# A six-layer local-attention network: TensorE's loop over one batch of a tile instead of both

### What is the reference?

```python
for i in range(6):
    x = attn_layer(shift_tokens(x), Wqkv[i], q_scale[i], k_scale[i], Wo[i]) + x
    x = ffn_layer(shift_tokens(x), ln_g[i], ln_b[i], W1[i], b1[i], W2[i], b2[i]) + x

# shift_tokens: the upper 64 channels come from the token before
def attn_layer(x, Wqkv, qs, ksc, Wo):      # 16 heads of 64
    q, k, v = split(x @ Wqkv)
    q, k = l2norm(q) * qs, l2norm(k) * ksc
    q, k = rotated(q, scale), rotated(k, 1 / scale)
    out = local_attention(q, k, v)         # windows of 32 see themselves and the window before
    return out @ Wo

def ffn_layer(x, g, bln, W1, b1, W2, b2):  # 341 hidden
    mu = x.mean(-1, keepdims=True)
    var = ((x - mu) ** 2).mean(-1, keepdims=True)
    xn = (x - mu) / sqrt(var + 1e-05) * g + bln
    a, gate = split(xn @ W1 + b1)
    return a * gelu(gate) @ W2 + b2
```

### What does the change do?

TensorE's loop body becomes one pass, that is one tile of one batch (two units), so its loop runs 96 times and not 48; the other compute engines keep a turn as the loop body, written as two passes. The feed-forward layer is done for each batch, in 256 columns, and the list of jobs is that of a pass. Buffers for queries, keys, the input tile, the attention output and the feed-forward layer hold one batch; the key halos of each batch are kept in small buffers of their own (two more GpSimd copies a unit). The copies that shift the input tile and the attention sum, and the addition of the layer norm's bias, go from VectorE to ScalarE. The output projection goes to the top of TensorE's body, the variance's square on ScalarE stands behind the copies of the transposed probabilities, and Gelu's table is loaded in each pass. The loads of the feed-forward parameters are split in three.

```diff
-def jobs_of_a_turn():
+def jobs_of_a_pass():
 
 
     return [
-        ("q0", 0, (2,), 0), ("q1", 0, (3,), 0), ("h0", None, (0, 1), 2), ("k0", 0, (2,), 0), ("k1", 0, (3,), 0),
-        ("h1", None, (2, 3), 2), ("h2", None, (0, 1), 2), ("nk", 0, (2,), 0), ("nq", 0, (3,), 0), ("wo0", None, (0,), 1),
-        ("q0", 1, (1,), 0), ("q1", 1, (2,), 0), ("out", None, (3,), 2), ("k0", 1, (1,), 0), ("k1", 1, (2,), 0),
-        ("nk", 1, (3,), 0), ("nq", 1, (1,), 0), ("v00", None, (2, 3), 0), ("v01", None, (0, 1), 0),
-        ("q0", 2, (2,), 0), ("q1", 2, (3,), 0), ("k0", 2, (0,), 0), ("k1", 2, (1,), 0),
-        ("wo1", None, (2,), 1), ("nk", 2, (3,), 0), ("nq", 2, (0,), 0), ("mean", None, (1,), 1),
-        ("q0", 3, (2,), 0), ("q1", 3, (3,), 0), ("k0", 3, (0,), 0), ("k1", 3, (1,), 0),
-        ("var", None, (2,), 1), ("nk", 3, (3,), 0), ("nq", 3, (0,), 0), ("v10", None, (2, 3), 0), ("v11", None, (0, 1), 0),
+        ("wo", None, (2,), 2), ("q0", 0, (3,), 0), ("q1", 0, (0,), 0), ("h0", None, (1,), 3), ("k0", 0, (2,), 0), ("k1", 0, (3,), 0),
+        ("h1", None, (0,), 3), ("h2", None, (2,), 3), ("nk", 0, (3,), 0), ("nq", 0, (1,), 0), ("mean", None, (0,), 2),
+        ("q0", 1, (2,), 0), ("q1", 1, (3,), 0), ("out", None, (1,), 3), ("k0", 1, (0,), 0), ("k1", 1, (2,), 0),
+        ("var", None, (3,), 2), ("nk", 1, (1,), 0), ("nq", 1, (0,), 0), ("v0", None, (2, 3), 0), ("v1", None, (0, 1), 0),
...
-        xin = sb("xin", [P, BATCH, TILE])
+        xin = sb("xin", [P, TILE])
...
-        ot = sb("ot", [P, BATCH, 2, 4, TILE])
+        ot = sb("ot", [P, UNITS, 4, TILE])
...
-            def average(t, name):
+            def average(p, name):
 
                 job = (name, None)
-                wait_free(pe, t, job)
+                wait_free(pe, p, job)
                 if name == "mean":
-                    pe.wait_ge(ff_dve, t * 4 + 2)
+                    pe.wait_ge(xf_shifted, p * 2 + 2)
                 else:
-                    pe.wait_ge(ff_act, t * 2 + 1)
-                nc.tensor.matmul(ps_of(job), mean_w[:], xf[:] if name == "mean" else xsq[:],
+                    pe.wait_ge(squares_ready, p + 1)
+                nc.tensor.matmul(ps_of(job)[:, 0:TILE], mean_w[:], xf[:] if name == "mean" else xsq[:],
                                  start=True, stop=True).then_inc(full[bank_of(job)], 1)
...
+            def body(j):
+                if has(j - 2):
+                    wait_alone(pe, wo_in, 16 * ((j - 2) // BOTH) + 16, spare["pe"])
+                    project(j - 2)
...
-                        scores(it, s - 1)
-                    if has(it, s - 2):
-                        turn(it, s - 2)
-                    if s == 0 and has_turn(it, 2):
-                        hidden(it - 2, 1)
-                        hidden(it - 2, 2)
-                    if s == 2 and has_turn(it, 1):
-                        project(it - 1, 1)
-                    if s == 3 and has_turn(it, 1):
-                        average(it - 1, "var")
-                    if has(it, s):
-                        norm_k(it, s)
...
+                    if has(j):
+                        if s == 0:
+                            wait_alone(pe, wqk_in, 32 * (j // BOTH) + 32, spare["pe"])
+                        qk(j, s, 0, 0)
+                        qk(j, s, 0, 1)
+                    if s == 0 and has(j - 3):
+                        wait_alone(pe, w1_in, 16 * ((j - 3) // BOTH) + 16, spare["pe"])
+                        hidden(j - 3, 0)
+                    if s == 1 and has(j - 3):
+                        wait_alone(pe, w2_in, 32 * ((j - 3) // BOTH) + 32, spare["pe"])
+                        hidden_out(j - 3)
+                    if has(j):
+                        qk(j, s, 1, 0)
+                        qk(j, s, 1, 1)
+                    last = before(j, s, 1)
+                    if has(last[0]):
+                        scores(j, *last)
+                    if has(j - 1):
+                        turn(j - 1, s)
+                    if s == 0 and has(j - 3):
+                        hidden(j - 3, 1)
+                        hidden(j - 3, 2)
+                    if s == 1 and has(j - 2):
+                        average(j - 2, "var")
+                    if has(j):
+                        norm_k(j, s)
+                        norm_q(j, s)
+                    if has(j - 1):
+                        weigh(j - 1, s)
+                    if s == 0 and has(j - 2):
+                        average(j - 2, "mean")
+                    if s == 1 and has(j):
+                        wait_alone(pe, wv_in, 16 * (j // BOTH) + 16, spare["pe"])
+                        value(j, 0)
+                        value(j, 1)
...
+            def shift_in(p, b):
+
+                for lower in range(2):
+                    r = slice(64 * lower, 64 * lower + 64)
+                    col = b * ROW + PAD - lower + tile_of(p) * TILE
+                    nc.scalar.copy(xin[r, :], xt[r, bass.ds(col, TILE)]).then_inc(xin_ready, 1)
+
+            def shift_x1(p, b):
+                wait_taken(act, p, ("wo", None))
+                for lower in range(2):
+                    r = slice(64 * lower, 64 * lower + 64)
+                    nc.scalar.copy(xf[r], x1[r, b, 1 - lower:1 - lower + TILE]).then_inc(xf_shifted, 1)
+
+            def move_normed(p):
+
+                act.wait_ge(xn_scaled, p + 1)
+                nc.scalar.activation(xn[:], xsq[:], ACT.Identity, bias=parn[:, LB:LB + 1]).then_inc(xn_ready, 1)
...
+                    if has(last[0]):
+                        invert(*last)
+                    if has(j):
+                        square(j, s, 1, 0)
+                        square(j, s, 1, 1)
+                    if s == 0 and has(j - 2):
+                        shift_x1(j - 2, b)
+                    if s == 0 and has(j - 3):
                         nc.scalar.preload_act_table(ACT.Gelu)
-                        open_gate(it - 2, 0)
-                    if s == 3 and has_turn(it, 1):
-                        square_deviation(it - 1)
-                    if has(it, s - 2):
-                        take_turned(it, s - 2)
-                    if s == 0 and has_turn(it, 2):
-                        open_gate(it - 2, 1)
...
+                    if has(j - 1):
+                        take_turned(j - 1, s)
+                    if s == 0 and has(j - 3):
+                        open_gate(j - 3, 1)
+                        open_gate(j - 3, 2)
+                    if s == 1 and has(j - 2):
+                        square_deviation(j - 2)
+                        log_variance(j - 2)
+                    if has(j):
+                        floor_k(j, s)
+                    if s == 1 and has(j - 2):
+                        invert_deviation(j - 2)
+                    if has(j - 1):
...
+                    if s == 1 and has(j):
+                        values(j, 0)
+                        wait_full(act, j, ("v1", None))
+                        if not (isinstance(j, int) and j + 1 >= PASSES):
+                            shift_in(j + 1, 1 - b)
+                    if s == 1 and has(j - 2):
+                        move_normed(j - 2)
+                    if s == 1 and has(j):
+                        values(j, 1)
+                    if has(last[0]):
...
+            def keep_k(p, s, b):
+                wait_alone(pool, added[1], p * UNITS + s + 1, spare["pool"])
+                nc.gpsimd.tensor_copy(khalo[:, b, s], kr[:, s, :, TILE:]).then_inc(k_kept, 1)
+
+            def keep_inv(p, s, b):
+
+                nc.gpsimd.tensor_copy(ihalo[:, b, s], kinv[:, s, :, TILE:]).then_inc(inv_kept, 1)
+
...
-            def body(it):
+            def body(j, b):
...
+                    last = before(j, s, 1)
+                    if has(j):
+                        if s == 0 and b == 0:
+                            wait_alone(pool, flag_ready, j // BATCH + 1, spare["pool"])
+                        bring_halo(j, s, b)
+                    if has(j - 1):
+                        normalise(j - 1, s)
+                    if has(last[0]):
+                        scale_q(*last)
+                    if has(j):
+                        join(j, s, 0)
+                        join(j, s, 1)
+                        keep_k(j, s, b)
+                    if has(last[0]):
+                        keep_inv(*last, b if s else 1 - b)
...
+            def normed(p):
+
+                wait_taken(dve, p, ("mean", None))
+                dve.wait_ge(rstd_ready, p + 1)
+                wait_alone(dve, norm_in, 16 * (p // BOTH) + 16, spare["dve"])
+                nc.vector.scalar_tensor_tensor(out=xsq[:], in0=xf[:], scalar=parn[:, LG:LG + 1],
+                                               in1=rstd[:], op0=ALU.mult, op1=ALU.mult).then_inc(xn_scaled, 1)
+
...
+                        normed(j - 2)
+                    if has(j):
+                        turn_norm(j, s)
+                    if s == 0 and has(j - 2):
+                        take_mean(j - 2)
+                    if s == 1 and has(j):
```

(203 more changed lines are left out.)

522 lines of the change are left out of this document (198 added, 324 removed).

### Where does the old version spend its time?

How to read it: one execution, slowest core, us unless ns; L and a number is a source line. 1 busy time by engine, 2 the same in 40 slices (tenths; PEclk the granted TensorE clock), 3 DMA queues, 4 the chain that set the end, 5 groups by cost and what they waited for, 6 DMA issues and landing times. The chain is left out here.

```text
span 4758.7 us, 129714 instructions
## 1 busy us (share of the span) xinstructions
PE 3837.3 (81%) x50656; PEld 2421.7 (51%) x50848; DVE 3461.1 (73%) x4510; ACT 2559.0 (54%) x3985; POOL 2204.5 (46%) x2059
## 2 busy tenths in 40 slices
PE   3556656656999888988889898888988889898886
PEld 1112222214666566666566665666656666566664
DVE  5777787876877767777677776777767777677774
ACT  2333333334666656666566665666656666566663
POOL 1232333334555545555455554455545555455552
PEclk7677777778999999999999999999999999999998
DMA  1000000004434444443444334434443444443433
GB/s 32 2 3 2 2 2 2 1 2 107 116 95 100 98 105 108 98 98 94 111 102 103 95 94 107 102 97 102 97 111 94 102 98 100 107 102 94 98 94 91
DMA packets 121855, 376.82 MB, mean 79 GB/s; under 512 B 35176, under 2 KB 40944, under 8 KB 111184
## 3 DMA queue, kind: packets, MB, share of 16 engines
q1 hardware_dynamic: 121360, 368.87, 31.6%
HBM read 50.11 MB, written 4.19 MB: 11 GB/s over the span
## 5 line engine op out<-in xcount | busy, mean ns | idle before, releaser
L1125 POOL TENSOR_TENSOR pr<-pr,qinv 128x512 f32<-128x512 f32 x384 | 418.1, 1109 | 1393.9 <-DVE pr L1232 1393.9
L788 PE MATMUL ring<-xin,wqk 128*128 128x256 f32 x3072 | 753.8, 393 | 172.8 <-issue 89.2
L788 PEld LDWEIGHTS ring<-xin,wqk 128*128 128x128 f32 x3072 | 588.2, 195 | 398.9 <-issue 247.0
L393 POOL TENSOR_TENSOR dBu<-dtx,bsp 128x1024 f32<-128x1024 f32 x128 | 323.4, 2529 | 751.7 <-DVE dtx L453 433.8
L967 ACT ACTIVATE sqs<-ring 128x512 f32<-128x512 f32 x768 | 441.5, 593 | 354.8 <-PE ring L788 353.1
L1013 ACT COPY prt<-ps_p 64x1024 f32<-64x1024 f32 x384 | 386.5, 1007 | 379.5 <-PE ps_p L848 377.3
L296 PE MATMUL ps_y<-hc,m_ident 128*128 128x512 f32 x512 | 376.0, 875 | 243.0 <-DVE hc L468 243.0
L1194 DVE SCALAR_TENSOR_TENSOR sines<-ring,parq,tabs 128x512 f32<-128x512 f32 x768 | 570.0, 742 | 0.0
L1239 DVE TENSOR_REDUCE ssum<-pr 128x16 f32<-128x1024 f32 x192 | 234.3, 1220 | 401.7 <-ACT pr L996 399.6
L461 DVE TENSOR_TENSOR_SCAN hs<-dA,state,dBu 128x512 f32<-128x512 f32 x256 | 508.2, 2025 | 21.2 <-POOL dBu L393 21.2
L1115 POOL TENSOR_TENSOR qr<-qr,moved 128x512 f32<-128x512 f32 x384 | 492.1, 1303 | 3.5 <-DMA moved<-sines 3.5
(11 more groups left out here) (130 smaller groups left out, 6339.5 us busy)
## 6 DMA issues: line engine op xcount, KB each, us to landing
moved<-sines SPq DMA_DIRECT2D x1536, 128.0 KB, 2.4
vals<-vals SPq DMA_DIRECT2D x96, 768.0 KB
tabs<-in_tables SPq DMA_DIRECT2D x49, 512.0 KB, 3.5
vals<-vals SPq DMA_DIRECT2D x96, 128.0 KB
vals<-vhalo SPq DMA_DIRECT2D x96, 128.0 KB
vhalo<-vals SPq DMA_DIRECT2D x95, 128.0 KB, 3.2
wqk<-in_wqk SPq DMA_DIRECT2D x6, 1024.0 KB, 4.8
wv<-in_wv SPq DMA_DIRECT2D x6, 512.0 KB, 4.5
```

What stands on the lines that cost most here:

```text
L788: last = nc.tensor.matmul(ps_of(job)[:, TILE * c:TILE * (c + 1)], wqk[:, kq, 4 * o + 2 * g + c, :], xin[:, b, :], start=True, stop=True)
L1125: nc.gpsimd.tensor_tensor(v, v, factor.unsqueeze(2).broadcast_to([P, NWIN, 2 * WIN]), ALU.mult).then_inc(q_scaled, 1)
```

### How long did it take before?

| | before |
|---|---|
| time, median of 3 runs (lowest to highest) | 4810.1 us (4760.04 to 4814.46) |
| the profiled execution's own time | 4760.48 us |
| its span | 4758.7 us |
| TensorE busy, of the span | 3837.3 us (81%) |
| VectorE busy | 3461.1 us (73%) |
| ScalarE busy | 2559.0 us (54%) |
| GpSimd busy | 2204.5 us (46%) |
| mean granted TensorE clock | 0.909 of full speed |

### Did it help?

The kernel now needs 9.2% more time.

| | before | changed |
|---|---|---|
| median (lowest to highest) of 4 runs each | 4791.0 us (4760.0 to 4814.5) | 5230.1 us (5225.3 to 5236.9) |
| ratio, 95% interval | 1 | 1.092 (1.085 to 1.100) |
| the profiled execution's own time | 4760.5 us | 5236.9 us |

The changed kernel is 9.2% slower, about 440 us. (A fourth run of before, at 4771.9 us, took its median from 4810.1 to 4791.0 us.) Its windows view of 2000 to 2800 us answers to the earlier trace rows (columns as there: PE, PEld, DVE, ACT, POOL busy, granted clock, DMA share, GB/s).

A forecast was written before the change was run, and what follows sets the result against it. TensorE, busy for 705.9 of 800 us, was taken as close to the limit; 250 + 110 + 190 - 65 - 130 - 40 gave 315 us, taken as 240 us for overlap: 5050 us, between 4860 and 5210.

The forecast's parts named there:

- the loop's edge: At the edge of TensorE's loop, the 2.3 us pause would come twice in a turn, adding 110 us.
- the softmax chain: Softmax with the gates takes 16 us against about 14 us of TensorE work: perhaps 2 us a pass, adding 190 us.
- The wait: TensorE stands at the variance product for ScalarE's copies and square, about 2.6 us a pass, adding 250 us.
- half-width products: TensorE's products at half width were said to cost little more; no size was given.
- its strongest case for faster: Half-length loop body never pauses for instructions, saving 52.2 us per 800, some 235 us; ends near 4680 us; faster 0.10.
- the transposes' pauses: TensorE's pauses ahead of the probabilities' transposes would be largely hidden behind the new waits, saving 130 us.
- the wait for transposed norms: TensorE's wait for the transposed norms, 14.3 us in 800, would end, saving about 65 us.
- parameter loads and a shorter drain: Parameter loads and a shorter drain would save some 40 us.
- VectorE's freed copies: Copies taken off VectorE were said to lie off the path; no saving was counted.
- 75 us off its own sum: Across the new waits, partial overlap was claimed, so the sum of 315 us was taken as 240 us.

### Why was the prediction wrong in size, and right in direction?

The forecast was 5050 us, slower, between 4860 and 5210; 5230.1 us were measured, 9.2% more than the 4791 us of before. Three steps of its sum failed: the loop's edge, put at a cost of 110 us, gave back 97; the softmax chain, put at 190 us, cost 355; and the lower clock behind the waits, 161 us, had no term. The first made the forecast too high and the other two too low, so that part of the error cancelled by luck.

**The main cause of the loss is one order on ScalarE.** The changed kernel squares the deviation for the variance behind the two copies of the transposed probabilities, and these copies need the transposes that stand right before the variance's product on TensorE. With the square alone put back ahead of the copies the kernel took 4871.4 us: 359 of the 439 us are gone, by the wait itself (256 us) and by products that run faster without it. The same order put into the old kernel alone, where it acts once in a turn and not twice, made that slower by 2.7% (4917.2 us).

**The wait was predicted, its price was not whole.** The prediction had 2.6 us in each pass, 250 us; measured are 150.8 us in 2400 us (56.5 passes), 2.67 us a pass or 256 us. Left out was what TensorE does behind the wait: of the 29 passes between 2000 and 3200 us, the products from the variance to the weighted values took 5.7 us in 24 (in one of them at a granted clock of 0.70, that is partly at 1.2 GHz) and 4.1 us in 5 (in one of them at 1.00). With the square put back all 31 passes between 2000 and 3200 us took 4.4 us, a pause of 0.3 us included. Over 2400 us, products took 34.98 us a pass against 33.30 before, 161 us in 96 passes; with the square put back they took 33.31 again. The stretch behind the square's wait alone makes about 125 us of this (1.57 us in 24 of 29 passes); the rest is not traced to single products. The sum of the prediction had no term for a lower clock. That half-width products cost little more was right: by the rows of the feed-forward products it is about 0.5 us a pass, and the rows of the projection hold 0.6 us less. The Trainium skill, "TensorE: Matmul & The Clock Gate", section "A second HAM failure mode: psum-queue depth-cycling", tells of another kernel, in bf16, whose clock swings between full and half rate as TensorE is idle for short times between groups of products. This trace agrees in the 0.70 above, though what TensorE waits for here is ScalarE.

**The loop's edge was taken with the wrong sign.** The prediction added 110 us, because the pause of 2.3 us at the edge would come twice in a turn. It did not come at all, and the 64.2 us in 2400 us that stood there before, 97 us over the layers, went. With them, issue pauses of TensorE fell from 64.2 us at the top of the body, 80.6 us ahead of the transposes and 22.6 us ahead of the weighted values in 2400 us (2.64 us a pass) to 0.37 us a pass, 218 us less. These pauses came with the reading of instructions and not with the jump, which is taken twice as often now: the instruction queue moved 7.78 MB before and 0.38 MB after, and with two passes in the body 8.57 MB, with pauses again and 75 us more. The prediction had named this as its strongest case for faster, and had given it only as a rival. That the transposes' pauses would go (130 us) came true: 122 us.

**The third term, 190 us for the softmax chain with the gates, was about half of what was measured and most of it went another way.** The prediction let TensorE stand because the softmax with the gates, from a unit's transposes to its normalised probabilities, takes 16 us and TensorE's own work in between only 14. Waits for the rotated queries and the normalised probabilities grew from 0.11 to 3.81 us a pass, 355 us: 96 us at the normalised probabilities, where the prediction's chain ends, and 259 us at the rotated queries. Moving two products with the gates out of that chain gave only 90 us and left the longest wait, 2.04 us for the rotated queries, as it was. What sets that wait, by the rows, is a loop that starts at TensorE's own weighted values: ScalarE copies them (1.01 us), loads the table for the exponential (1.28 us), takes the exponentials (1.15 us), and VectorE sums (1.22 us), inverts (0.25 us) and rotates; the projection of 3.7 us, which stood behind the weighted values before, is no longer there to cover it. No run put it back, so its part is read from the rows alone. With the table loaded earlier, the square put back and the gates moved, the longest such wait was 0.8 us and the kernel took 4714.8 us, 1.4% less than before the change; the square or the gates alone had left it at 2.0 us. On the table's price the Trainium skill, "ScalarE: Activation LUTs", section "What ACT_TABLE_LOAD costs", has about 1283 ns and about 1380 ns more of draining. The rows agree with the first, 1.28 us, and show nothing of the second, as the exponentials began 0.01 us behind the load.

**Smaller terms.** The end of the wait for transposed norms was right (65 us said; 43.4 us in 2400 us, 66 us, are gone). Of the 40 us from parameter loads and a shorter drain, 24 us show, in the wait for the rotation's parameters (0.74 to 0.49 us a pass). That VectorE's freed copies lie off the path was right in part: on ScalarE some of them went ahead of the exponentials of the second unit, and with these exponentials put ahead of them and of one copy of the values the kernel took 86 us less. Last, the prediction took 75 us off its own sum because waits would overlap. No such discount shows: as measured the terms make 256 + 355 + 161 - 218 - 66 - 24 = 464 us, against 450 us by the longer pass and 439 us by the times.

What stays open: the single price of loading the tables in each pass, of the projection's new place and of each moved copy was not measured, and neither was the table's new place without the square and the gates.

### What carries over to other kernels?

When work is cut into smaller passes, follow each product of TensorE back through the in-order program of the engine that feeds it: a small operation that stands behind a copy of TensorE's latest result turns into a round trip in every pass, and can cost more than its wait: here the products behind it ran at a lower clock in 24 of 29 passes. A change can hold a gain beside a larger loss: here the shorter loop body had 218 us less of pauses while orders on ScalarE and VectorE added far more (with three of them altered the changed kernel took 515 us less), so look for the orders before the change is given up. And ask whether a pause marked "issue" is the reading of instructions, by the traffic of the instruction queue, before it is counted for each turn of a loop.

### What did the runs show of the hardware?

That half a loop body would run without its instructions being read again was held possible, but the forecast counted against it. TensorE's records in 2400 us before the change (32853 products and 32979 weight loads in 31.75 turns) make 2073 in a turn, and each turn went with about 475 / 48 = 9.9 instruction packets of 16.4 KB, 162 KB in all; a body half as long left 23 packets in the whole run, and no pauses at the loop's edge.
